# Filler lists fetched in the attention stage, rows cleared two tiles later

**Profile.** The page is one execution under the profiler, slowest core; times in us unless marked ns, Lnnn a source line. Parts: engine busy times, 40 slices in busy tenths (PEclk is TensorE's granted clock), DMA queues, the critical chain, the costliest instruction groups (busy, mean ns, idle before and its releaser), DMA issues. The chain is left out here.

```text
span 1217.0 us, 15604 instructions
## 1 busy us (share of the span) xinstructions
PE 1042.3 (86%) x4756; PEld 799.0 (66%) x4756; DVE 777.3 (64%) x1801; ACT 544.6 (45%) x914; POOL 795.3 (65%) x767
## 2 busy tenths in 40 slices
PE   4699898966289999996699979999799899999884
PEld 2487676745268888872477757777577666766663
DVE  7666666638466666642577855555477666688874
ACT  3455555722134444431344534343344445566652
POOL 6268878736777756455866656665665575588883
PEclk9799999988589999996799989999899999999998
DMA  8422222120233353215654322232343576656682
GB/s 266 155 77 66 77 77 77 44 49 17 68 55 104 96 156 122 88 58 164 200 163 153 130 73 92 78 96 73 113 136 123 165 239 232 218 172 215 211 281 89
DMA packets 91702, 154.28 MB, mean 127 GB/s; under 512 B 36562, under 2 KB 36812, under 8 KB 91370
## 3 DMA queue, kind: packets, MB, share of 16 engines
q0 software_dynamic: 37200, 79.00, 22.2%
q1 hardware_dynamic: 53056, 71.79, 17.8%
q10 hardware_dynamic: 1364, 2.50, 0.8%
HBM read 102.07 MB, written 67.95 MB: 140 GB/s over the span
## 5 line engine op out<-in xcount | busy, mean ns | idle before, releaser
L190 PE MATMUL n_mm<-w_slot_hi,n_hi 128*128 128x512 f32 (+2 forms) x276 | 114.9, 416 | 1.1 <-DVE n_lo L2191 1.1
L1586 POOL DMA_INDIRECT out<-n_s,node_of x39 | 39.9, 1024 | 108.6 <-ACT n_s L1655 68.5
L190 PE MATMUL n_mm<-w_slot_lo,n_hi 128*128 128x512 f32 (+2 forms) x276 | 109.2, 396 | 0.0
L190 PE MATMUL n_mm<-w_slot_hi,n_lo 128*128 128x512 f32 (+2 forms) x276 | 109.1, 395 | 0.0
L330 ACT ACTIVATE waste<-key_row,key_col 125x2500 bf16<-125x2500 f32 x40 | 94.7, 2369 | 5.7 <-PEq L160 5.7
L297 POOL DMA_INDIRECT order<-node_i,place_i x79 | 78.6, 994 | 24.1 <-issue 24.1
L190 PE MATMUL n_mm<-w_dense_hi,n_hi 128*128 128x512 f32 x196 | 90.2, 460 | 2.5 <-DVE n_h L1709 2.5
L190 PE MATMUL n_mm<-w_dense_lo,n_hi 128*128 128x512 f32 x196 | 78.6, 401 | 0.0
L190 PE MATMUL n_mm<-w_dense_hi,n_lo 128*128 128x512 f32 x196 | 78.3, 399 | 0.0
L1580 POOL TENSOR_TENSOR n_xs<-n_xs,half_c 128x512 f32<-128x512 f32 (+1 forms) x59 | 76.2, 1293 | 2.1 <-DMA n_xs<-in_x,node_of 0.8
L1574 POOL DMA_INDIRECT n_xs<-in_x,node_of x59 | 59.4, 1008 | 17.1 <-issue 16.8
(11 more groups left out here) (395 smaller groups left out, 3377.1 us busy)
## 6 DMA issues: line engine op xcount, KB each, us to landing
neigh<-res SPq DMA_DIRECT2D x60, 256.0 KB, 3.1
x_src<-x SPq DMA_DIRECT2D x20, 256.0 KB, 2.0
z_rows<-z SPq DMA_DIRECT2D x20, 256.0 KB, 2.6
z_rows<-res SPq DMA_DIRECT2D x20, 256.0 KB, 2.4
n_xs<-x_src SPq DMA_DIRECT2D x20, 256.0 KB, 3.1
x_mid<-n_x SPq DMA_DIRECT2D x19, 256.0 KB, 2.3
m_mid<-n_h SPq DMA_DIRECT2D x19, 256.0 KB
n_xs<-x_mid SPq DMA_DIRECT2D x19, 256.0 KB, 2.9
```

The lines of the kernel that those rows point to most:

```text
L190: last = nc.tensor.matmul(bank[0:m, :], a[:, k, 0:m], b[:, k, :], start=(n == 0), stop=(n == 3 * KC - 1))
L1586: self.pool.indirect_dma_start(out, bass.IndirectOffsetOnAxis(ap=node_of[0:m, c:c + 1], axis=0), s2[c % NS][0:m, :], None, bounds_check=se ...
```

**Starting point.**

| what | value |
|---|---|
| time, median | 1220.49 us (lowest 1218.18) |
| the profiled execution: time, span | 1218.71 us, 1217.0 us |
| TensorE matmul busy | 1042.3 us (86%) |
| VectorE busy | 777.3 us (64%) |
| GpSimd busy | 795.3 us (65%) |
| ScalarE busy | 544.6 us (45%) |

**Computes.**

```python
x_norm = layernorm(x) * ln_g + ln_b
q, k, v = (x_norm @ W + b for W, b in ((Wq, bq), (Wk, bk), (Wv, bv)))
ws = sum_over_head(q[src] * k[dst]) * SCALE * edge_attr_8        # 2500 x 8
e = exp(ws - segment_max(ws, src)[src])
att = e / (segment_sum(e, src)[src] + 1e-16)
values = segment_sum(att[:, :, None] * v[dst], src)              # 10000 x 512
x = layernorm(x + (x + (values @ W1 + b1) @ W2 + b2))
m, n = x @ W0_1, (x @ W1_1)[src]                                 # then the convolution
h = relu(node_vec[:, None] * m + segment_sum(edge_weight[:, None] * n, dst) + gb1)
...                                                              # a second convolution, a layer norm
```

**Change tried.** GpSimd fetches the filler lists of the first two groups at the start of the attention stage instead of near the end of the preparing stage, and makes the second group's node list in tile 0 instead of ahead of all tiles. VectorE clears the running totals at the end of its first step (three tiles ahead of tile 0), and the unused rows of four tiles at the end of its third, instead of ahead of all steps. TensorE waits for the cleared totals at the matmuls that read them.

```diff
@@ preparing stage, GpSimd
-                bound = pool.to_reg(N - 1)
...
                 low(0)
                 low(1)
-                pool.wait_ge(s_pick, 6)
-                fetch_fillers(pool, 0, bound)
-                fetch_fillers(pool, 1, bound)
                 low(2)
@@ attention stage, GpSimd
                 def step(a):
                     at(fetch_x, a.later(2))
-                    if 1 <= a.c < 4:
+                    if 0 <= a.c < 4:
                         find_nodes(a.c + 1)
                     if 0 <= a.c < 3:
                         fetch_fillers(pool, a.c + 2, bound["N"])
...
+                fetch_fillers(pool, 0, bound["N"])
                 clear_lists()
+                fetch_fillers(pool, 1, bound["N"])
                 find_nodes(0)
-                find_nodes(1)
                 tiles(pool, step, ET, UN, before=2)
@@ attention stage, VectorE
-                for rows in x1 + z:
-                    nc.vector.memset(rows[96:P, :], 0.0).then_inc(a_blank, 1)
-                nc.vector.memset(total_hi[1][:, :].bitcast(F32), 0.0)
-                nc.vector.memset(total_lo[1][:, :].bitcast(F32), 0.0).then_inc(a_zero, 1)
+                def clear_totals():
+                    nc.vector.memset(total_hi[1][:, :].bitcast(F32), 0.0)
+                    nc.vector.memset(total_lo[1][:, :].bitcast(F32), 0.0).then_inc(a_zero, 1)
+
+                def clear_rows():
+                    for rows in x1 + z:
+                        nc.vector.memset(rows[96:P, :], 0.0).then_inc(a_blank, 1)
+
                 nc.vector.memset(den_kept[1][:, :], 0.0).then_inc(a_zero, 1)
...
                     at(scale, a)
+                    if a.c == -3:
+                        clear_totals()
+                    if a.c == -1:
+                        clear_rows()
@@ attention stage, TensorE, sums_of
                     if a.early(1):
-                        pe.wait_ge(a_zero, 2)
+                        pe.wait_ge(a_zero, 1)
...
-                    if not a.early(1):
+                    if a.early(1):
+                        pe.wait_ge(a_zero, 2)
+                    else:
                         pe.wait_ge(a_tot_lo, a.t)
```

**Effect.** New time over old: 0.9912, so faster.

The changed kernel takes 1208.83 us against 1219.34 us (medians of six runs each), a ratio of 0.9912 (95% interval 0.9892 to 0.9931). One run of before, of 2620.22 us, was disturbed; the ratio leaves it out, and without it the median of before is 1218.18 us. The profiled execution after took 1206.12 us with a span of 1204.4 us.

What follows compares the result with a forecast made beforehand. The prediction took GpSimd's late end before the barrier between the preparing and attention stages as the bound. Removing that wait, with the added work hidden or absorbed, gave 1220.5 - 10.3 = 1210.2 us, predicted as 1210, between 1205 and 1217.

Steps and rivals of the forecast that it cites:

- The barrier comes 10.3 us earlier: End of the preparing stage: without the eight fetches GpSimd ends at about 307.6 us instead of 317.9, close to VectorE's end.
- GpSimd's late start in the attention stage is just hidden: Attention stage's head: first row fetch at about 15.4 us instead of 4.6, rows landing at about 19, first used at 20.8.
- The postponed work is absorbed in the middle: Middle stretch of the attention stage: TensorE is busy for all 80.00 us, GpSimd for 53.44, so the whole rest shifts earlier.
- the way named to a loss: First three attention tiles: late GpSimd delivers rows and fields too late, some 4 us lost on each, ending at 1222 us.
- The moved clears: Head of VectorE's attention queue: six clears leave, about 1 us before the first matmuls; four return before the first addition; counted as nothing.

**Why the prediction was right, and where its sum was not.**

The main cause is GpSimd's tail in the preparing stage. Before, GpSimd issued eight fetches there and only then made the low half of the third weight, until 317.93 us, while VectorE's last operation began at 306.83. With the fetches moved into the attention stage that subtraction follows its high half, and the stage takes 42.82 us instead of 52.86. With the fetches moved alone the kernel took 1211.7 us against 1218.7, and its stage 43.37 us; with the clears moved alone it took 1218.7 us, and its stage 53.11. With four of the eight fetches left there the stage was 5.8 us shorter, and with the subtraction put ahead of the eight fetches the kernel took 1225.8 us, and its stage 57.02. Of GpSimd's tail, 7.9 us were the extra length of two fetches that ran beside VectorE's scans (5.41 and 5.05 us, the others 1.26). The prediction counted the end of the tail and not that; with eight short fetches in the same place the subtraction would, by an estimate, have ended near 310 us, which no run tried.

Point by point:

- The barrier comes 10.3 us earlier, with GpSimd and VectorE ending close together: right. The traces show 10.04 us, with GpSimd done at 304.23 us and VectorE at 304.81.
- GpSimd's late start in the attention stage is just hidden: right, and as close as said. The rows were forecast for about 19 us after the stage's first GpSimd instruction and wanted at 20.8. In the changed kernel the fetch was issued at 322.75 us; with the 3.5 us that such a fetch took in the median from issue to landing, its rows came near 326.3 (an estimate), and the addition at 326.84 waited last for TensorE. With the fetches moved and the clears left ahead of VectorE's steps, the addition did wait for the rows.
- The postponed work is absorbed in the middle, where GpSimd has slack: right in what it cost but for about 0.6 us, and wrong in the place. The twenty additions take 200.6 us from first to last instead of 200.0. GpSimd did not catch up in the middle: its tenth fetch of rows still started 12.2 us later after the stage's first load than before (108.6 against 96.4 us), and only the twentieth was nearly level (0.7 us later). It cost nothing because the rows still came in time. What grew is one interval between two additions, 12.1 us instead of 10.6. It grew not because GpSimd was late with rows, which was the way named to a loss, but because its subtraction of a later weight now met a VectorE operation. Making a load behind GpSimd's scatters later took a wait of ScalarE away and left that interval at 12.0 us.
- The moved clears, put at about 1 us at the head of the stage, count as nothing: wrong beside the moved fetches. By themselves they were nothing (ratio 1.0004). With the fetches moved, and one of SyncE's loads a step later in both kernels, it took 1208.7 us with the clears moved too, and 1213.3 with them ahead, on the same chip. At the head the traces show no more than was allowed: TensorE's first matmul of the segment sums comes 5.5 us after the stage's first load in the changed kernel, and 6.1 with the clears ahead. That the forecast of 1210.2 us came so close is in part luck: this gain, left out, made up for the fetches being worth 7 us in time by themselves and not 10.

Open: of the 4.6 us between those two, the traces place 1.5 in the stretches that the clears touch. The rest lies in stretches where both kernels do the same work. The mean granted clock of the two profiled executions was 0.936 with the clears ahead and 0.943 with them moved, and no run tells whether that belongs to the clears. So of the 10.5 us measured, about 7 are shown to come from the fetches alone, and the other 3 to 5 only from both moves together. That VectorE's operations, held while they met the subtraction, made the longer interval is read from the traces of several kernels; no run took away that meeting alone.

**What to carry to other kernels.**

At a barrier, ask which engine ends last and what the others do then. Work that nothing needs before the barrier, on that engine, can cost up to its full length there, and can be nearly free behind it, if the engine has slack before its first result is wanted. After such a move read the next stage again for what the shifted engine now runs beside: the twenty tiles took between 200.0 and 204.0 us here, by which operations of VectorE met GpSimd's subtractions and loads. And where the same code varies by 3.8 us from trace to trace, take the size of a change from many runs, and from a pair of traces only the place.

**What the runs showed of the hardware.**

Two things were not expected. In the kernel before, a fetch of a filler list that GpSimd started while VectorE ran a scan of 5.35 us took 5.41 us, and the next one, beside a second scan, 5.05; the other eighteen took 1.24 to 1.73 us. And the other way round, VectorE operations on operands in SBUF (the on-chip memory) that met GpSimd's subtraction of two such operands took 2.46, 2.81, 2.87 and 1.80 us instead of 0.68, 0.69, 0.68 and 0.28, and ended 0.1 to 0.6 us after it, while those that read PSUM (where TensorE puts its products) kept 0.68 us. The Trainium skill says of this, on its page "SBUF — State Buffer", section "Who interferes with whom", that a VectorE instruction with two SBUF inputs contends with a GpSimd instruction that reads SBUF, and that the later of the two waits for the whole of the other. The traces agree with it in the operations with two SBUF inputs (2.46, 2.81 and 2.87 us). The fourth (1.80 us) compares one SBUF input with a number for each partition, so it is not this case, and no run shows what held it.
